# Attention on one core: value products placed before the next mask, both half projections in one block

### What does this kernel compute?

```python
q = layernorm(x) @ Wq + bq          # 16 heads of 16 channels
k = ctx @ Wk + bk
v = ctx @ Wv + bv
scores = where(causal, q @ k.T / sqrt(16), -inf)     # per head, 128 x 128
out = softmax(scores) @ v           # layer 0 merges three dilated, masked branches
x = x + out @ Wo + bo
```

### What was edited?

In TensorE's slot, the turn of the slot's first unit follows directly on that of the last unit of the slot before, both half projections come next in one block, and the four value products move to the end of the slot, behind the turn of the second unit and that of the reciprocals. TensorE's waits for the halved queries and the keys move from behind the mask to a place ahead of the value products in the slot before. VectorE takes the row maxima of units 1, 2 and 3 earlier in its order, and inverts the sums after a copy instead of before it.

```diff
@@ -534,9 +534,9 @@
                                 wait(pe, exp_done, UP * p + UNITS * (s - 1) + u + 1)
                             pe.matmul(score_bank[s][u], q16[at, :], k16[at, :].unsqueeze(1).broadcast_to([32, UH, P]),
                                       start=start, stop=True, skip_group_check=not start)
-                    if s == 0:
-                        pe.wait_ge(halves_ready, p + 1)
-                        pe.wait_ge(kT_ready, p + 1)
+                    if s == 0 and is_(p, 0):
+                        pe.wait_ge(halves_ready, 1)
+                        pe.wait_ge(kT_ready, 1)
                     for i in range(UH):
                         m, e = divmod(i, 2)
                         for u in range(UNITS):
@@ -591,19 +591,21 @@
                             project_k(p + 2, b)
                         if exists:
                             turn_p(before[0], before[2] - 1)
+                        turn_p(p, UNITS * s)
                         for half in range(2):
-                            if half:
-                                turn_p(p, UNITS * s)
-                                if exists:
-                                    for u in range(UNITS, 0, -1):
-                                        times_v(before[0], before[1], before[2] - u)
-                                turn_p(p, UNITS * s + 1)
-                                if exists:
-                                    turn_recip(before[0], before[2] // UNITS - 1)
                             if s == 0 and more(p, 1):
                                 project_q(p + 1, 1 - b, half)
                             if s == 1 and not is_(p, 0):
                                 project_o(p - 1, half)
+                        turn_p(p, UNITS * s + 1)
+                        if exists:
+                            turn_recip(before[0], before[2] // UNITS - 1)
+                        if s == 1 and more(p, 1):
+                            pe.wait_ge(halves_ready, p + 2)
+                            pe.wait_ge(kT_ready, p + 2)
+                        if exists:
+                            for u in range(UNITS, 0, -1):
+                                times_v(before[0], before[1], before[2] - u)
 
                 busy(pe, S, 0, 8)
                 turn_n(0)
@@ -816,19 +818,19 @@
                         if s == 0 and not (is_(p, 0) or is_(p, 1)):
                             residual(p - 2)
                         row_max(p, UNITS * s)
+                        row_max(p, UNITS * s + 1)
                         if exists:
+                            keep_p(before[0], UNITS * before[1] + 2)
                             invert(*before)
-                            keep_p(before[0], UNITS * before[1] + 2)
                         if s == 0 and more(p, 2):
                             rest_n(p + 2, b)
-                        row_max(p, UNITS * s + 1)
+                        row_max(p, UNITS * s + 2)
                         if exists:
                             keep_p(before[0], UNITS * before[1] + 3)
-                        row_max(p, UNITS * s + 2)
                         if s == 1 and not (is_(p, 0) or is_(p, 1)):
                             stats(p - 2)
+                        row_max(p, UNITS * s + 3)
                         keep_p(p, UNITS * s)
-                        row_max(p, UNITS * s + 3)
                         keep_p(p, UNITS * s + 1)
                         if exists:
                             keep_o(*before)
```

### What does the profiler show before the change?

The page is one execution under the profiler, slowest core; times in us unless marked ns, Lnnn a source line. Parts: engine busy times, 40 slices in busy tenths (PEclk is TensorE's granted clock), DMA queues, the critical chain, the costliest instruction groups (busy, mean ns, idle before and its releaser), DMA issues. The chain is left out here.

```text
span 2900.4 us, 78879 instructions
## 1 busy us (share of the span) xinstructions
PE 2758.4 (95%) x26816; PEld 2551.4 (88%) x26816; DVE 2244.0 (77%) x6196; ACT 1866.4 (64%) x6875; POOL 1574.0 (54%) x1816
## 2 busy tenths in 40 slices
PE   6999999799999999998999999999999999999857
PEld 5889999689999999997899999999988999998447
DVE  6998888877777777776877777777778888888735
ACT  6899999745555555555544444444449999998535
POOL 4576666567777777776422222222225666665666
PEclk9999999899999999999999999999999999999979
DMA  6000000010000000000100000000010000000245
GB/s 232 21 17 19 15 19 12 2 66 10 11 11 11 11 11 12 11 11 17 34 12 11 11 11 11 11 11 13 6 38 27 15 19 15 19 15 6 97 152 165
DMA packets 56479, 88.30 MB, mean 30 GB/s; under 512 B 6958, under 2 KB 42799, under 8 KB 55472
## 3 DMA queue, kind: packets, MB, share of 16 engines
q1 hardware_dynamic: 48848, 66.97, 7.4%
q0 software_dynamic: 6528, 16.92, 1.6%
q10 hardware_dynamic: 864, 1.84, 0.2%
HBM read 58.28 MB, written 28.48 MB: 30 GB/s over the span
## 5 line engine op out<-in xcount | busy, mean ns | idle before, releaser
L689 ACT ACTIVATE L_probs<-bank,L_neg_max 128x128 f32<-128x128 f32 x2048 | 720.4, 386 | 39.0 <-DVE L_neg_max L773 37.1
L689 ACT ACTIVATION_READ_ACCUMULATOR L_probs<-bank,L_neg_max 128x1 f32 x2048 | 461.9, 226 | 0.0
L1918 ACT ACTIVATE M_inter<-bank 128x512 f32<-128x512 f32 x256 | 153.2, 599 | 385.5 <-PE bank L69 385.5
L780 DVE COPY L_probsT<-bank 128x512 f32<-128x512 f32 x512 | 347.5, 679 | 64.7 <-PE bank L555 43.7
L773 DVE TENSOR_REDUCE L_neg_max<-bank 128x4 f32<-128x512 f32 x512 | 349.4, 683 | 48.9 <-PE bank L544 48.8
L67 PE MATMUL bank<-W_hi,M_nT_hi 128*128 128x384 f32 (+1 forms) x1024 | 364.5, 356 | 9.2 <-DVE M_qkv L1502 4.3
L68 PE MATMUL bank<-W_hi,M_nT_lo 128*128 128x384 f32 (+1 forms) x1024 | 346.8, 339 | 0.0
L69 PE MATMUL bank<-W_lo,M_nT_hi 128*128 128x384 f32 (+1 forms) x1024 | 346.2, 338 | 0.0
L555 PE MATMUL bank<-constants,L_probs 128*128 128x128 f32 x2048 | 319.6, 279 | 14.5 <-DVE L_probsT L780 9.8
L1985 DVE TENSOR_TENSOR M_inter_lo<-M_inter,M_inter_hi 128x512 fp32r<-128x512 f32 x256 | 184.9, 722 | 176.9 <-ACT M_inter_hi L1919 172.9
L67 PE MATMUL bank<-W_hi,M_inter_hi 128*128 128x256 f32 x1024 | 291.0, 284 | 5.7 <-DVE M_inter_lo L1985 3.2
(11 more groups left out here) (339 smaller groups left out, 8977.2 us busy)
## 6 DMA issues: line engine op xcount, KB each, us to landing
L_ctx_in<-in_ctx SPq DMA_DIRECT2D x64, 256.0 KB, 2.6
M_tile<-M_sorted SPq DMA_DIRECT2D x72, 130.0 KB, 2.2
x_all<-in_x SPq DMA_DIRECT2D x8, 1024.0 KB, 9.9
raw_weights<-in_weights SPq DMA_DIRECT2D x2, 4096.0 KB, 15.5
hs<-M_hs SPq DMA_DIRECT2D x64, 128.0 KB, 1.7
M_hs<-hs SPq DMA_DIRECT2D x31, 256.0 KB, 2.6
raw_weights<-in_weights SPq DMA_DIRECT2D x1, 2048.0 KB, 8.7
M_sorted<-M_fill SPq DMA_DIRECT2D x12, 130.0 KB
```

The source lines that it names most:

```text
L689: last = act.activation(probs[:, k % UNITS, i, :], score_bank[s][u][:, i, :], ACT.Exp, bias=neg_max[:, s, u, i:i + 1], scale=-1.0, accum_o ...
L780: dve.tensor_copy(probsT[:, u], pT_ps[s][u]).then_inc(pT_ready, 1)
L1918: act.activation(inter[:, e % 2], up_bank[e % 2], ACT.Gelu).then_inc(M.inter_ready, 1)
```

### How long did it take before?

| | |
|---|---|
| time, median of 3 runs | 2902.46 us (2898.52 to 2903.46) |
| the profiled execution's own time | 2902.18 us |
| its span | 2900.4 us |
| busy over the span: PE, PEld, DVE, ACT, POOL | 2758.4, 2551.4, 2244.0, 1866.4, 1574.0 us |
| busy within 300 to 500 us, first attention: PE | 200.00 us |
| PEld, DVE, ACT, POOL there | 181.64, 178.58, 188.07, 127.30 us |
| busy within 2200 to 2500 us, second attention: PE | 300.00 us |
| PEld, DVE, ACT, POOL there | 272.25, 267.02, 282.10, 191.47 us |
| ACT exponentials and their sums (L689), 2048 each | 720.4 and 461.9 us |
| DVE copies of turned probabilities (L780), 512 | 347.5 us |
| DVE row maxima (L773), 512 | 349.4 us |
| granted TensorE clock in both stretches | 1.00 |

### What was expected?

TensorE was taken to bound the attention: 0.4 to 0.6 us a pair saved less 0.34 added leaves 0.05 to 0.3, over 64 pairs 3 to 19 us; taking 11 gave 2891 us, range 2866 to 2916.

### What happened to the run time?

Slower: a run takes 4.5% more time than it did.

The changed kernel takes 3033.83 us (median of 8 runs, 3031.56 to 3036.35) against 2902.53 us before (8 runs): a ratio of 1.0454, 95% interval 1.0443 to 1.0465. It is 131.3 us slower, 1.03 us for each of the 128 slots. The forecast was 2891 us.

What follows compares the result with a forecast made beforehand.

Steps and rivals of the forecast that it cites:

- the term of 0.2 us a pair: At the mask: its wait for the last transposed unit's copy should vanish behind 1.08 us of value products, saving 0.2 us a pair.
- the list of added waits: TensorE, even slot: the first unit's early transposes wait for ScalarE's exponentials, about 0.34 us a pair; no other new wait counted.
- A mask that was busy for 0.91 us, where another took 0.67, had waited for a copy.: Masks at 409.78 and 402.15: the longer one read as waiting for the copy of the last transposed unit.
- Fewer changes between kinds of products on TensorE save 0.1 to 0.2 us a slot.: TensorE: half projections and value products no longer stand between transposes; two changes of kind fewer save 0.1 to 0.2 us a slot.
- Both gains together: On TensorE, fewer changes of kind plus the mask's vanished wait: 0.4 to 0.6 us a pair saved.
- The early turn of the first unit waits for its exponentials and costs 0.34 us a pair.: Even slot: transposes through at about 414.37, exponentials only at 414.71; a new wait of about 0.34 us a pair.
- The output copy comes 1.2 us later against the mask, and idle time takes that up.: VectorE and GpSimd: keeping and spreading the output come about 1.2 us later against the mask, absorbed by idle time there.
- The strongest way to the other side, 2921 us.: Changes of kind cost nothing; exponentials' wait and later output copy add 0.3 us a pair; slower by over 0.2%: chance 0.20.

### Why was the prediction wrong?

**The main cause.** The 16 heads of a sequence are four units; TensorE turns each unit's probabilities with four transposes (a turn), and VectorE copies each turned unit to one of four places in `probsT`, from where the value products read it a slot, that is a sequence, later. The change delays the value products to the end of the slot, and they are what frees these places for the next copies. The copies of units 0 and 1 then cannot start before the products, and the next causal mask, which overwrites the PSUM banks that they read, cannot start before the copies. With two more places for the copies, and the order of the change untouched, the kernel took 2924.71 us instead of 3033.83: 109 of the 131 us. From products to the end of the scores each slot shrank by 0.91 to 0.96 us. The rest is the early turn of the first unit: with it put back too, the time was 2895.28 us, 6 us below the kernel before (2901.41 us beside it).

**The step that failed** is the term of 0.2 us a pair: the mask's wait for VectorE's copies was to be gone, since 1.08 us of value products would stand in front of the mask. It took the products as cover for the copies, and never asked what the copies themselves wait for; so the list of added waits named only the one for the exponentials. The wait on `pv_done` stands in `keep_p`, a function the change calls but does not edit. Instead of winning 0.2 us a pair, the products in front of the mask cost 1.7 to 1.9 (109 us over 64 pairs; 0.91 to 0.96 us a slot in the rows): VectorE stood idle for 1.99 us in front of two copies of 1.29 us, and the mask stood behind it.

**Point by point.**

- *A mask that was busy for 0.91 us, where another took 0.67, had waited for a copy.* Right. With VectorE's order alone changed, the last row maximum no longer delayed those copies, and the even slot went from 8.31 to 8.11 us. But that gain belongs to VectorE's order, not to the products, and the same order made the turn of unit 3 wait in the odd slot, 7.62 to 7.84 us. Together it moved the time from 2901.51 to 2904.55 us.
- *Fewer changes between kinds of products on TensorE save 0.1 to 0.2 us a slot.* The size fits, but no run moved this alone. With six places an odd slot took 7.71 us, with VectorE's order alone 7.84. These two kernels differ also in the place of the first turn and of the waits for keys and queries, so 0.13 us is a net figure. Both gains together were put at 0.4 to 0.6 us a pair; with six places and the first turn back between the halves a pair took 15.65 to 15.72 us instead of 15.93, so 0.2 to 0.3 us were had in that stretch, net of what VectorE's order costs in the odd slot.
- *The early turn of the first unit waits for its exponentials and costs 0.34 us a pair.* The wait is there, 0.30 us on the turn in the changed kernel, and the size was too small: with six places, moving that turn back between the halves took 29.4 us away, 0.46 us a pair.
- *The output copy comes 1.2 us later against the mask, and idle time takes that up.* The first half was too large: the copy starts 0.46 us behind the start of the mask in the changed kernel, where it stood between 0.16 us ahead and 0.07 behind. Nothing speaks against the second: VectorE's next row maxima still wait for the scores, 0.29 us at 416.77.
- *The strongest way to the other side, 2921 us.* It named the early turn and the output copy. Without the places' wait this is about where the kernel lands (2924.71 us), so the rival had the smaller cost and lacked the larger one too. That the two numbers are so near is partly luck, as nothing shows a cost of the output copy.

**Cover for the copies is what both orders are about.** With the value products alone put back behind the first unit's turn the kernel took 3021.35 us, still 120 above before. With both half projections in one block ahead of the second unit's turn, nothing but the reciprocals' turn was left to cover the copy of unit 1, which ends 1.32 us after that turn begins. One half put back behind it brought 2936.12 us. In the kernel before, a half projection covered this copy; in the changed one the products should, and cannot, since they gate it.

**Not separated.** TensorE's waits for keys and queries were moved in no run of their own. They stood ahead of the products in the kernel of 2895.28 us too, and no wait for them shows on TensorE between 300 and 500 us, there or in the changed kernel. In the two kernels with six places the unrounded output also lies in another scratch tile; that was not run alone.

The Trainium skill, "Perfetto Trace Analysis", section "Optimization Strategy", says that a gap which repeats on the engine that should be saturated can mean that there is not enough SBUF or PSUM for the next tile to be allocated. This case's traces agree: the two stops of 0.23 and 0.21 us at the mask came back in every slot, and two more places in SBUF removed them.

### What carries over to other kernels?

When work that reads a buffer is moved later, list who writes the buffer next and who waits for that writer, before counting the moved work as cover for anything: here reader, copy and mask formed a circle through a wait in a function that was not edited. In a saturated loop ask of every short producer (a turn) how much other work stands between it and the consumer of its bank, since taking that cover away can cost as much as a new wait: here 120 us against 131. Before reordering, check whether two more buffers are to be had: here the same order with six places instead of four, and one turn put back, was worth 139 us.

### What did the runs show of the hardware?

- Behind a mask that had waited, the 32 score products took 1.19 us to the next group's start (415.46 to 416.65 in the changed kernel, 410.31 to 411.50 in the kernel before); behind one that had not, 0.99 to 1.05 us. Why is not shown: part of it can be mask products that the wait held back, as the scores follow the last seven of them after 0.32 us, and eight that did not wait after 0.44.
- The listed waits understate the loss. On PE the changed kernel shows 0.23 + 0.21 us at the mask, while its slots lost 0.9 us to it; the line of PEld, 22.1 us in 44 waits or 0.5 us each, is nearer, though some 0.2 us a slot stand there in the kernel with six places too (5.0 us in 25 gaps), where the mask waits for nothing. The page shows PE at 93% busy over the span after and 95% before, though the attention pairs had become 13% longer. The Trainium skill, "Perfetto Trace Analysis", section "Identifying the Most-Contended Engine", warns that matmul busy time is not a good measure of how close TensorE is to roofline, as pipelined instructions look smaller in the trace, and names MFU and the busy share of the weight loads instead. This case agrees on the weight loads: in 300 to 500 us PE fell from 200.00 to 186.28 us (7%), PEld from 181.64 to 163.08 us (10%), nearer to the 11% fewer pairs in the same time.
- Value products split in two groups of 16 took 0.58 + 0.57 us instead of 1.01 for 32, and four transposes in front of them 0.53 us instead of 0.36 in front of a projection. So in these rows a change of kind cost 0.14 to 0.17 us. The group that stood in front of the mask can hold part of that mask's wait for a copy.
